# First attention of a two-layer graph network: eviction of PSUM by one broadcast multiplication, and sums of eight chunks added in halves

**Profiler page.** How to read it: one execution, slowest core, us unless ns; L and a number is a source line. 1 busy time by engine, 2 the same in 40 slices (tenths; PEclk the granted TensorE clock), 3 DMA queues, 4 the chain that set the end, 5 groups by cost and what they waited for, 6 DMA issues and landing times. The chain is left out here.

```text
span 4272.1 us, 160696 instructions
## 1 busy us (share of the span) xinstructions
PE 3744.1 (88%) x66260; PEld 2842.9 (67%) x66260; DVE 3695.7 (87%) x8698; ACT 2650.2 (62%) x2393; POOL 1808.7 (42%) x1064
## 2 busy tenths in 40 slices
PE   7988789888898989898888998996888988888986
PEld 4555455555555555555555656884888988888986
DVE  5666699999999999999999998873888988988986
ACT  3333455555555555555555554774988888888885
POOL 1111477777777777777777775331000000000000
PEclk9999899999999999999999999998999999999998
DMA  6767421212212212122121213663212122122121
GB/s 208 235 222 227 127 59 35 59 42 53 60 35 61 49 45 61 35 60 55 41 59 37 58 35 123 229 204 129 81 50 89 46 78 89 54 69 89 54 69 61
DMA packets 360135, 370.91 MB, mean 87 GB/s; under 512 B 157552, under 2 KB 324592, under 8 KB 353264
## 3 DMA queue, kind: packets, MB, share of 16 engines
q1 hardware_dynamic: 359408, 360.31, 28.6%
HBM read 222.89 MB, written 137.36 MB: 84 GB/s over the span
## 5 line engine op out<-in xcount | busy, mean ns | idle before, releaser
L709 POOL TENSOR_TENSOR attend_rest<-attend_probs 128x1024 f16<-128x1024 f32 x832 | 1576.1, 1895 | 551.1 <-ACT attend_probs L637 516.5
L637 ACT ACTIVATE attend_probs<-attend_probs,const_exp_bias 128x1024 f32<-128x1024 f32 x1024 | 1176.5, 1149 | 951.0 <-DVE attend_probs L648 950.8
L648 DVE SCALAR_TENSOR_TENSOR attend_probs<-attend_s_ps,layer_clip_mask 128x1024 f32<-128x1024 f32 x1024 | 1227.2, 1199 | 21.5 <-PE attend_s_ps L588 21.1
L1403 PE MATMUL attend_acc<-attend_high,attend_positive 128*128 128x65 bf16 x8192 | 1084.0, 196 | 107.8 <-DVE attend_negative L1488 48.1
L1403 PE MATMUL attend_acc<-attend_low,attend_positive 128*128 128x65 f16 x8192 | 1084.1, 196 | 42.0 <-issue 41.6
L1403 PE MATMUL attend_acc<-attend_high,attend_negative 128*128 128x65 bf16 x8192 | 1083.8, 196 | 9.2 <-issue 9.1
L1403 PE MATMUL attend_acc<-attend_low,attend_negative 128*128 128x65 f16 x8192 | 1083.5, 197 | 7.1 <-issue 6.8
L1435 ACT ACTIVATE attend_sign<-attend_src_row,attend_factors 128x2048 int8<-128x2048 f32 x512 | 988.1, 1989 | 143.6 <-DVE attend_positive L1483 128.0
L1403 PEld LDWEIGHTS attend_acc<-attend_high,attend_positive 128*128 128x128 fp8e4 x8192 | 822.0, 100 | 114.2 <-issue 111.6
L614 PEld LDWEIGHTS attend_o_ps<-attend_values,attend_probs 128*128 128x128 bf16 x6656 | 612.7, 97 | 358.4 <-issue 324.5
L1403 PEld LDWEIGHTS attend_acc<-attend_low,attend_positive 128*128 128x128 fp8e4 x8192 | 812.1, 99 | 45.4 <-issue 45.4
(11 more groups left out here) (131 smaller groups left out, 5947.2 us busy)
## 6 DMA issues: line engine op xcount, KB each, us to landing
attend_src_row<-src_rows SPq DMA_DIRECT2D x32, 1024.0 KB, 4.9
v_ones<-finish_v SPq DMA_DIRECT2D x16, 1072.0 KB, 8.3
attend_value_rows<-v_ones SPq DMA_DIRECT2D x32, 536.0 KB, 3.4
v_split<-project_v_out SPq DMA_DIRECT2D x32, 520.0 KB, 3.0
v_whole<-project_v_sum SPq DMA_DIRECT2D x32, 520.0 KB, 4.9
attend_values<-v_split SPq DMA_DIRECT2D x32, 520.0 KB, 6.2
attend_whole<-v_whole SPq DMA_DIRECT2D x32, 520.0 KB, 7.9
project_x_in<-in_x SPq DMA_DIRECT2D x32, 512.0 KB, 5.9
```

The lines of the kernel that those rows point to most:

```text
L637: nc.scalar.activation(probs[u % P_RING][:], probs[u % P_RING][:], ACT.Exp, bias=c.exp_bias[:], scale=SCALE).then_inc(probs_ready, 1)
L648: nc.vector.scalar_tensor_tensor(out=probs[u % P_RING][:], in0=s_ps[u % S_RING][:], scalar=-RAW_CLIP, in1=c.clip_mask[:, KT * j:KT * (j + ...
L709: nc.gpsimd.tensor_tensor(rest[u % P_RING][:], p[:], p[:].bitcast(BF16)[:, :, 1::2], ALU.subtract).then_inc(rest_ready, 1)
L1403: mm = nc.tensor.matmul(to[:, side * DV:(side + 1) * DV], matrices[side][:, j2, cols], part[:, side, j, :], start=first, stop=False, skip_ ...
```

**Timings so far.**

| | before |
|---|---|
| median time | 4269.63 us |
| the profiled execution: time | 4274.95 us |
| its span | 4272.1 us |
| busy, whole span: TensorE / VectorE / ScalarE / GpSimd | 88% / 87% / 62% / 42% |
| busy in the stretch 800 to 2400 us: TensorE / VectorE / ScalarE / GpSimd | 1441.8 / 1542.7 / 888.2 / 1189.9 us |
| VectorE masks in that stretch | 774, or one every 2.07 us |
| granted TensorE clock in that stretch | 0.99 |

**Task.**

```python
B, N, F, H, CHUNK = 8, 2048, 256, 4, 256   # Dh = 64, Nc = 8 chunks
scores = einsum('bhnd,bhjcd->bhnjc', q, kc) / sqrt(Dh)
scores = clip(scores, -10.0, 10.0)
scores = where(mask == 0, -10.0, scores)
attn = softmax(scores, axis=-1)                  # within each chunk of 256 keys
ctx = einsum('bhnjc,bhjcd->bhnd', attn, vc)      # summed over the eight chunks
```

**Patch.** The four scaled evictions of a unit become one multiplication of all four tiles by the inverses, each repeated over 64 columns; its result goes to a slot of its own in SBUF. The eight slots of a group are added in four instructions (two of 512 elements, one of 512 on their results, one of 256 into the context), one behind every second eviction of the next group. The reciprocals have four buffers in place of two. Of 16 units, 14 in place of 13 go through GpSimd. TensorE's loop is turned by one unit; the order of its work stays.

```diff
-        inverse = [sb(f"inverse{i}", [P, QT], F32) for i in range(2)]
+        inverse = [sb(f"inverse{i}", [P, QT], F32) for i in range(O_RING)]
+        scaled = [sb(f"scaled{i}", [P, NCH, QT, DH], F32) for i in range(2)]
-        BY_REST = [u % 16 not in (4, 9, 14) for u in range(BODY_UNITS)]
+        BY_REST = [u % 16 not in (5, 13) for u in range(BODY_UNITS)]
-                hold(sp, evicted, O_RING + NCH * (NQ * (H * b + h) + g + 1), sp_held)
+                hold(sp, summed, 2 + NQ * (H * b + h) + g + 1, sp_held)
 # TensorE
-            for u in range(AHEAD):
+            for u in range(AHEAD + 1):
                 scores(0, u)
             with pe.Fori(0, PAIR_COUNT - 1) as it:
                 for u in range(BODY_UNITS):
-                    scores(it, u + AHEAD)
                     products(it, u)
+                    scores(it, u + AHEAD + 1)
 # VectorE
             def evict(it, u):
-                for t in range(QT):
-                    part, factor = o_ps[u % O_RING][:, t, 0:DH], inverse[u % 2][:, t:t + 1]
-                    if j == 0:
-                        last = nc.vector.tensor_scalar(context[i][:, t, :], part, factor, None, ALU.mult)
-                    else:
-                        last = nc.vector.scalar_tensor_tensor(out=context[i][:, t, :], in0=part, scalar=factor,
-                                                              in1=context[i][:, t, :], op0=ALU.mult, op1=ALU.add)
-                last.then_inc(evicted, 1)
+                if j == 0:
+                    dve.wait_ge(summed, GROUPS * it + group + 1)
+                nc.vector.tensor_tensor(scaled[group % 2][:, j], o_ps[u % O_RING][:, :, 0:DH],
+                                        inverse[u % O_RING][:].unsqueeze(2).to_broadcast([P, QT, DH]), ALU.mult
+                                        ).then_inc(evicted, 1)
+            def add_chunks(it, group, stage):
+                i = group % 2
+                before = 3 * (GROUPS * it + group)
+                if stage == 0:
+                    dve.wait_ge(evicted, O_RING + NCH * (GROUPS * it + group + 1))
+                    to, with_ = scaled[i][:, 0:2], scaled[i][:, 4:6]
+                elif stage == 1:
+                    to, with_ = scaled[i][:, 2:4], scaled[i][:, 6:8]
+                elif stage == 2:
+                    dve.wait_ge(partly_summed, before + 2)
+                    to, with_ = scaled[i][:, 0:2], scaled[i][:, 2:4]
+                if stage < 3:
+                    nc.vector.tensor_tensor(to, to, with_, ALU.add).then_inc(partly_summed, 1)
+                    return
+                dve.wait_ge(partly_summed, before + 3)
+                if not (isinstance(it, int) and it == 0 and group < 2):
+                    dve.wait_ge(context_stored[i], DMA * (NQ * it + group // 2))
+                nc.vector.tensor_tensor(context[i][:], scaled[i][:, 0], scaled[i][:, 1], ALU.add).then_inc(summed, 1)
+            def finish_unit(it, u, first):
+                group, j = u // NCH, u % NCH
+                evict(it, u)
+                if j % 2 == 0 and group > 0:
+                    add_chunks(it, group - 1, j // 2)
+                elif j % 2 == 0 and not first:
+                    add_chunks(it - 1, GROUPS - 1, j // 2)
             def step(it, u, first, last):
                 if behind:
-                    evict(*at)
+                    finish_unit(*at, first=first)
```

More of the change, by code:

```diff
@@ L508, in attend_layer0 @@
         evicted = sem("evicted")
+        partly_summed = sem("partly_summed")
+        summed = sem("summed")
         context_stored = [sem(f"context_stored{i}") for i in range(2)]
@@ L624, in _ @@
                 for u in range(BODY_UNITS):
-                    scores(it, u + AHEAD)
                     products(it, u)
+                    scores(it, u + AHEAD + 1)
             for u in range(BODY_UNITS):
-                if u + AHEAD < BODY_UNITS:
-                    scores(PAIR_COUNT - 1, u + AHEAD)
                 products(PAIR_COUNT - 1, u)
+                if u + AHEAD + 1 < BODY_UNITS:
+                    scores(PAIR_COUNT - 1, u + AHEAD + 1)
         @block.scalar
@@ L653, in invert @@
             def invert(it, u):
[L654 to L658, removed]
+                dve.wait_ge(probs_free, P_RING + BODY_UNITS * it + u + 1)
+                nc.vector.reciprocal(inverse[u % O_RING][:], o_ps[u % O_RING][:, :, DH]).then_inc(inverse_ready, 1)
@@ L660, in evict @@
             def evict(it, u):
-                count = BODY_UNITS * it + u
                 group, j = u // NCH, u % NCH
-                i = group % 2
[L664 to L667, removed]
-                    dve.wait_ge(context_stored[i], DMA * (NQ * it + group // 2))
-                for t in range(QT):
-                    part, factor = o_ps[u % O_RING][:, t, 0:DH], inverse[u % 2][:, t:t + 1]
-                    if j == 0:
-                        last = nc.vector.tensor_scalar(context[i][:, t, :], part, factor, None, ALU.mult)
-                    else:
-                        last = nc.vector.scalar_tensor_tensor(out=context[i][:, t, :], in0=part, scalar=factor,
-                                                              in1=context[i][:, t, :], op0=ALU.mult, op1=ALU.add)
@@ L676, in evict @@
-                last.then_inc(evicted, 1)
+                dve.wait_ge(inverse_ready, BODY_UNITS * it + u + 1)
+                if j == 0:
[4 more added lines that the diff above has]
+            def add_chunks(it, group, stage):
+                i = group % 2
+                before = 3 * (GROUPS * it + group)
[12 more added lines that the diff above has]
+                if not (isinstance(it, int) and it == 0 and group < 2):
+                    dve.wait_ge(context_stored[i], DMA * (NQ * it + group // 2))
+                nc.vector.tensor_tensor(context[i][:], scaled[i][:, 0], scaled[i][:, 1], ALU.add).then_inc(summed, 1)
@@ L685, in step @@
                 if behind:
-                    evict(*at)
+                    finish_unit(*at, first=first)
             dve.sem_inc(evicted, O_RING)
+            dve.sem_inc(summed, 2)
             for u in range(MASK_AHEAD):
@@ L699, in _ @@
                 invert(PAIR_COUNT - 1, u)
-                evict(PAIR_COUNT - 1, u)
+                finish_unit(PAIR_COUNT - 1, u, first=False)
+            for stage in range(4):
+                add_chunks(PAIR_COUNT - 1, GROUPS - 1, stage)
         @block.gpsimd
```

**After the run.** Run time went up by 9.5%.

| | before | after |
|---|---|---|
| median time | 4269.85 us (4 runs) | 4678.20 us (4 runs, 4661.98 to 4692.85) |
| ratio after to before | | 1.0952, 95% interval 1.0913 to 1.0991 |
| profiled span | 4272.1 us | 4672.5 us |
| first to last mask on VectorE | 484.8 to 2589.9 us | 484.8 to 3012.6 us |
| VectorE masks from 800 to 2400 us | 774, one in 2.07 us | 643, one in 2.49 us |

The whole loss lies in the first attention. Its masks span 422.7 us more; what follows the last mask became 22.3 us shorter (1682.2 to 1659.9 us), in code that the change doesn't touch. (The stage's masks run from 484.8 to 2589.9 us before, a little later than the 420 to 2550 us given with the time and profile before.)

The account below looks back on a forecast made before the run. VectorE was taken to bound the stage, with additions waiting on GpSimd: 2.5 us a unit against 2.07, some 440 us more, less a little for additions finding GpSimd idle, gave 4640 us, 8 times in 10 between 4330 and 4740.

Parts of the forecast that it names:

- VectorE sets the pace: First attention: VectorE bounds the stage, masks of two units starting 1.99 us apart, on average 2.07 us for each of 1024 units.
- Its own work falls by 0.2 us a unit: VectorE alone, evictions replaced by a multiplication and additions: a unit falls to about 1.81 us, a gain of some 0.2.
- An addition waits for the whole GpSimd instruction: Additions with both inputs in SBUF wait out GpSimd's 1.9 us subtraction, read from the projection's 4.21 us beside 2.07.
- The wait is 1.4 us, every second unit, and a pair takes 5.05 us: Addition ready at 1.5 us, subtraction ending at 2.9: a pair is 3.07 + 0.6 + 1.4, or 2.5 us a unit.
- the case of GpSimd falling behind: Additions meet the boundary after two subtractions: wait 0.8 us, pair 4.5 us, 190 us more; thought the less steady order.
- that of no wait on VectorE's side: Rival: 4.21 us is the instruction's own cost; GpSimd sets about 1.98 us a unit, ending near 4180 us; faster 0.22.
- the little it took off for additions that find GpSimd idle: A reduction of unstated size from the some 440 us of added time, for additions that meet no running subtraction.

**Why the prediction was right, and where it was loose.**

The main cause, shown: the new additions read both inputs from SBUF and wait for GpSimd's running subtraction, which reads two inputs there as well. With the same additions, in the same places, taking one input from PSUM, the kernel took 4142 us against 4678 us with the change and 4270 us before. (That kernel leaves out the sum of the eight chunks, and releases a PSUM tile behind the addition where there is one.) An addition of 512 elements fell there from 1846 ns to 676. From 800 to 2400 us the wait, an addition's mean less its mean with one input from PSUM (676 ns for 512 elements, 411 for 256), sums up like this:

| kernel | a unit | wait on GpSimd in it | the rest |
|---|---|---|---|
| before | 2.07 us | none | 2.07 us |
| the change | 2.49 us | 0.53 us | 1.96 us |
| the change, GpSimd's subtraction in halves | 2.21 us | 0.31 us | 1.89 us |
| the change, 13 of 16 units through GpSimd as before | 2.38 us | 0.41 us | 1.97 us |
| the change, second input of the additions from PSUM | 1.96 us | none | 1.96 us |

One unit is 1600 us over the masks in the stretch; the wait for the change is (240 x 1.170 + 81 x 0.725) / 643. Without the waits the change and its variants at whole subtractions come to the same 1.96 us, so the wait accounts for the differences between them. With the halves the rest is 0.07 us less, about what VectorE was less idle a unit (0.09 us in place of 0.15).

*VectorE sets the pace.* Right: before, it was idle 57.0 us of 1600 at the reciprocal, and TensorE waited 146.5 us for masks.

*Its own work falls by 0.2 us a unit.* Right for the work: the multiplication took 0.41 us (estimated 0.42), the additions 0.68 where undisturbed (estimated from 0.69), and a unit without any wait or idle time fell from 1.99 to 1.82 us. But with VectorE's idle time in it, as in the table, the price of a unit fell by 0.11 us only. The prediction left out what VectorE waits for TensorE once it is faster: 109.5 us in 817 units with the PSUM input, 93.6 us in 643 with the change, 57.0 in 774 before.

*An addition waits for the whole GpSimd instruction.* Right, and the step that decided the sign. It rested on one pair of records in the projection, 4.21 us beside 2.07, which could also have been an instruction that is dear by itself. The trace of before holds the answer: the same instruction ran once ahead of GpSimd's first subtraction (at 35.26 us), and took 2.29 us.

```profile
22.33 2.29 DVE L424 SCALAR_TENSOR_TENSOR project_code<-project_adj_in,project_if_zero 128x2048 bf16<-128x2048 int32 x1
```

With each subtraction cut in two halves the mean wait fell from 1.17 to 0.61 us: it shrinks with the instruction ahead. The Trainium skill, SBUF — State Buffer, section "Who interferes with whom", says that a VectorE instruction with two SBUF inputs contends with a GpSimd instruction that reads SBUF; the same page of the Trainium skill, section "Summary: rules for kernel authors", says that the second one to issue blocks until the first has finished. The trace agrees: 1.92 us behind a subtraction just begun, 0.68 us behind none.

*The wait is 1.4 us, every second unit, and a pair takes 5.05 us.* The mechanism was right, the size a little high: in the steady stretches an addition took 1.92 us, a wait of 1.24, and a pair 4.90 us (the prediction's terms, 3.07 + 0.6 + 1.4, add to 5.07). The subtraction did end 1.36 us after the addition's start, but the addition was done 0.56 us behind that end, 0.12 less than its 0.68 alone. The mean wait of 1.17 us is less still because TensorE's stalls shift some additions to the end of a subtraction; one of 256 elements at 1515.99 took 0.42 us, its length alone, beside a subtraction that ended at 1516.07. Neither the case of GpSimd falling behind (a wait of 0.8 us, 4.5 us a pair) nor that of no wait on VectorE's side came about.

*The total.* It came nearer than its terms, and that much is luck. Per unit the prediction had 0.70 us of wait and about 1.83 us of the rest, before the little it took off for additions that find GpSimd idle; measured were 0.53 and 1.96 us. A wait too high and an idle time left out nearly cancel: 2.53 against 2.49 us.

*The sum.* Over the stage, the additions waited 448 us for the 384 of 512 elements and 91 us for the 128 of 256. VectorE's other work fell by about 175 us (the stage's length less VectorE's idle time in it: 2013.9 us before, 1839.3 with the PSUM input). Its idle time rose by 69 us (91.2 to 160.3). That makes 433 us; the stage grew by 422.7. The 22 us that the part behind the stage lost are not explained: the second attention, the same code in all of these kernels, ran 1236 us from first to last product before and 1210 to 1224 us in the four others.

**What to carry to other kernels.**

Before a VectorE instruction is moved to read both inputs from SBUF, look at what GpSimd does at that moment: beside a GpSimd that works for three quarters of the time (1190 of 1600 us before), one multiplication and half an addition a unit, 1.24 us, cost more than the four evictions with one input in PSUM, 0.85 us. Three ways to shorten the wait of 0.53 us a unit were measured. Keeping one input in PSUM removed it, in a kernel that leaves out the sum of the chunks; halving GpSimd's instructions left 0.31 us; taking GpSimd's work away beside two additions of eight left 0.41 us. No kernel with the whole sum became faster than before. And count such a wait by means: an instruction two or three times as long as its twin elsewhere, with no idle time before it, is waiting inside its record.

**What the runs showed of the hardware that was not expected.**

The wait between an addition and a subtraction is recorded as busy time, on both engines: VectorE's share of the span stayed at 87% while 643 units passed in 1600 us in place of 774, and GpSimd's mean rose from 1895 to 2075 ns.

TensorE's clock fell too. In the changed kernel, windows of 2 us (TensorE busy and count, weight loads, VectorE, ScalarE, GpSimd, granted clock, DMA share, GB/s):

```profile
1506.00:1508.00 2.00, 0.36 (x12) 0.24 (x8) 2.00 (x4) 0.02 (x1) 2.00 (x2) 1.00 0.00 0
1508.00:1510.00 2.00, 2.00 (x16) 1.46 (x17) 2.00 (x5) 1.62 (x2) 1.29 (x2) 0.93 0.00 0
1510.00:1512.00 2.00, 2.00 (x12) 1.61 (x13) 2.00 (x3) 0.66 (x1) 2.00 (x2) 0.50 0.00 0
1512.00:1514.00 2.00, 2.00 (x27) 1.16 (x24) 1.25 (x2) 1.04 (x1) 1.40 (x1) 0.50 0.00 0
```

After a stretch in which it was busy for 0.36 of 2 us, TensorE ran at 1.2 GHz (0.50) for some 6 us. In that time and just behind it VectorE, else the pacemaker, was idle 1.18 and 0.61 us for its products. What made the clock fall just then was not tested. Over 800 to 2400 us the mean granted clock was 0.93, against 0.98 with the PSUM input. VectorE's idle time per unit was much the same in both (0.15 and 0.13 us), so the slower clock is at most a small part of the loss.
